# Moving one addition between engines, loading later layers' weights in the layer before, and reordering the slots of a pipelined kernel of four gated layers

**Profile.** How to read it: one execution, slowest core, us unless ns; L and a number is a source line. 1 busy time by engine, 2 the same in 40 slices (tenths; PEclk the granted TensorE clock), 3 DMA queues, 4 the chain that set the end, 5 groups by cost and what they waited for, 6 DMA issues and landing times. The chain is left out here.

```text
span 1097.2 us, 22531 instructions; the slowest of 8 cores (1075.9 to 1097.2 us)
## 1 busy us (share of the span) xinstructions
PE 955.5 (87%) x8061; PEld 666.0 (61%) x8061; DVE 752.2 (69%) x1584; ACT 695.2 (63%) x1928; POOL 362.0 (33%) x344
## 2 busy tenths in 40 slices
PE   4899998599997678999999999999999999856785
PEld 2556666246675245667666666666777777644553
DVE  4545553435664787898898888988878778433565
ACT  2565655248875565777777777777766777522564
POOL 2512232112342235443543454444354334210000
PEclk9899999689999888999999999999888888766998
DMA  7000000500000464434542572653445222015000
GB/s 208 24 1 1 1 1 2 164 1 1 2 1 14 131 154 109 109 52 81 148 93 49 96 141 46 121 126 49 79 101 122 45 53 66 9 44 160 1 1 6
DMA packets 36358, 71.70 MB, mean 65 GB/s; under 512 B 10880, under 2 KB 16280, under 8 KB 36248
## 3 DMA queue, kind: packets, MB, share of 16 engines
q1 hardware_dynamic: 36248, 70.26, 28.1%
HBM read 51.11 MB, written 1.05 MB: 48 GB/s over the span
## 5 line engine op out<-in xcount | busy, mean ns | idle before, releaser
L2484 ACT ACTIVATE l2f_p<-ps,l2f_negmax 128x96 f32<-128x96 f32 x384 | 125.6, 340 | 54.8 <-DVE l2f_negmax L2223 54.0
L1910 PE MATMUL ps<-l2f_wqkv,l2f_xsT 128*128 128x512 f32 x288 | 150.3, 647 | 2.4 <-DMA l2f_b<-L_ffn_b_dram 1.4
L64 ACT ACT_TABLE_LOAD x109 | 139.8, 1283 | 6.4 <-PEq L37 3.9
L280 POOL TENSOR_TENSOR l_p<-l_p,l_rinv 128x256 f32<-128x256 f32 (+18 forms) x64 | 74.7, 1168 | 198.0 <-DVE l_rinv L274 198.0
L1752 POOL TENSOR_TENSOR l2f_cosd<-l2f_cosd,l2f_rn 128x1024 f32<-128x1024 f32 x48 | 91.3, 1901 | 139.3 <-DVE l2f_cosd L2216 139.3
L1796 POOL TENSOR_TENSOR l2f_p<-l2f_p,l2f_rinv 128x384 f32<-128x384 f32 x96 | 82.4, 858 | 71.4 <-DVE l2f_rinv L2231 71.4
L1947 PE MATMUL ps<-l2f_kT,l2f_qT 64*64 64x96 f32 x1536 | 90.2, 261 | 0.0
L1947 PEld LDWEIGHTS ps<-l2f_kT,l2f_qT 64*64 64x64 f32 x1536 | 71.1, 141 | 25.3 <-issue 25.3
L1910 PEld LDWEIGHTS ps<-l2f_wqkv,l2f_xsT 128*128 128x128 f32 x288 | 51.9, 201 | 47.1 <-issue 39.1
L2484 ACT ACTIVATION_READ_ACCUMULATOR l2f_p<-ps,l2f_negmax 128x1 f32 x384 | 78.4, 204 | 0.0
L1982 PEld LDWEIGHTS ps<-l2f_pT,l2f_vw 96*64 96x64 f32 x1536 | 55.3, 143 | 36.1 <-issue 27.7
(11 more groups left out here) (280 smaller groups left out, 2121.2 us busy)
## 6 DMA issues: line engine op xcount, KB each, us to landing
mamba_rows<-mamba_low_rank SPq DMA_DIRECT2D x64, 256.0 KB, 7.9
l2f_wqkv<-L_ffn_Wqkv_dram SPq DMA_DIRECT2D x18, 512.0 KB, 9.8
l2f_vw<-l2f_vt SPq DMA_DIRECT2D x24, 384.0 KB, 4.2
l_w<-L_w_dram SPq DMA_DIRECT2D x10, 768.0 KB, 11.3
l2f_vw<-l2f_vt SPq DMA_DIRECT2D x24, 256.0 KB, 3.6
l2f_wo<-L_ffn_Wo_dram SPq DMA_DIRECT2D x6, 512.0 KB
l2f_vw<-l2f_vt SPq DMA_DIRECT2D x18, 128.0 KB, 2.3
l2f_w<-L_ffn_W_dram SPq DMA_DIRECT2D x6, 344.0 KB
```

What stands on the lines that cost most here:

```text
L64: self.nc.scalar.preload_act_table_set(name)
L280: self.nc.gpsimd.tensor_tensor(self.p[:, n % self.bufs, :, 0:nk], self.p[:, n % self.bufs, :, 0:nk], self.rinv[:, n].unsqueeze(2).broadcas ...
L1910: ins = nc.tensor.matmul(g.ps[:, 2 * (k % 2) + hf], xsT[:, WINDOW + t * P:WINDOW + (t + 1) * P], wqkv[:, d % SLOTS, k * HD + hf * 512:k * ...
L2484: ins = nc.scalar.activation(p[:, i % 2, c], g.ps[:, 4, c * KW:(c + 1) * KW], ACT.Exp, bias=negmax[:, s, col:col + 1], accum_out=rowsum[:, ...
```

**Starting point.**

| what | value |
|---|---|
| median of 3 runs (lowest to highest) | 1089.74 us (1087.29 to 1090.34) |
| the profiled execution's own time; span of its slowest core, 3 | 1099.03 us; 1097.2 us |
| spans of the eight cores | 1075.9 to 1097.2 us |
| core 3, busy: PE, DVE, ACT, POOL | 955.5, 752.2, 695.2, 362.0 us |
| core 3, busy in 530 to 605 us (middle of the third stage): PE, DVE, ACT, POOL | 70.66, 65.18, 58.21, 34.72 of 75 us, granted clock 1.00 |
| core 3, the same in 755 to 830 us | 73.14, 61.86, 53.94, 32.62 of 75 us, granted clock 0.85 |
| DVE addition cosd + swp (128x1024), 48 of them | 59.1 us, 1230 ns each |
| POOL product cosd * inverse norm (128x1024), 48 of them | 91.3 us, 1901 ns each |

**Reference program.**

```python
xn = layernorm(x)
x = x + attention_like(xn) * silu(ffn_like(xn))
```

```python
q, k, v = split(shift_tokens(y) @ Wqkv[i], 3)
q = l2norm(q) * qs;  k = l2norm(k) * ksc
q = q * cos * scale + rotate_half(q) * sin * scale     # k likewise, with 1/scale
y = softmax(mask(q @ k_window.T * 8)) @ v_window @ Wo[i] + y
y = (a * gelu(gate)) @ W2[i] + b2[i] + y   # a, gate = split(layernorm(shift_tokens(y)) @ W1[i] + b1[i])
```

**Patch.**

- Layer norm: in the first and third stages the second normalization no longer reads xn. VectorE works out (1 + eps) * var + eps * eps beside var + eps, GpSimd takes both powers in one operation, and the twice-normalized tile is made from x. The third stage no longer transposes xn at its start.
- Loads: the second stage's weights (not its experts) are loaded during the first stage, the third stage's during the second. The first stage's loads are reordered and have semaphores of their own. The second stage clears no probability tile.
- Third stage: the addition cosd + swp moves to GpSimd; swp has two buffers; the floor of the squared norms is a tensor operand; the slots of all four engines have new orders, with the Mamba prologue up to five slots ahead of the tile. (The ScalarE slot, reordered in the same way, is left out below.)
- Fourth stage: the DRAM tile has the final layout, written by 8 strided stores from two queues and read by one load, in place of one store and 16 loads; experts of all but the first group are loaded after the keys.

Of the matrix-multiply slot only the new order is shown.

```diff
-        nc.vector.tensor_scalar(self.mv[:, :, 1], self.mv[:, :, 1], LN_EPS, None, ALU.add).then_inc(self.var_ready, 1)
+        nc.vector.tensor_scalar(self.var[:, 0], self.mv[:, :, 1], LN_EPS, None, ALU.add).then_inc(self.var_ready, 1)
+        if self.twice:
+            nc.vector.tensor_scalar(self.var[:, 1], self.mv[:, :, 1], 1.0 + LN_EPS, LN_EPS * LN_EPS,
+                                    ALU.mult, ALU.add).then_inc(self.var_ready, 1)
         dve.wait_ge(self.rstd_ready, 1)
...
+    def vector_again(self, dve, out, semaphore):
+
+        for n in range(NT):
+            self.nc.vector.tensor_scalar(out[:, n], self.g.x[:, n], self.mv[:, n, 0:1], self.rstd[:, 1, n:n + 1],
+                                         ALU.subtract, ALU.mult).then_inc(semaphore, 1)
+
     def tensor(self, pe):
         g = self.g
         if self.k == 0:
             pe.wait_ge(self.consts_loaded, 32)
+        elif self.k == 2:
+            return
         for n in range(NT):
             pe.wait_ge(self.xn_ready, n + 1)
...
-        pool.wait_ge(self.var_ready, 1)
-        self.nc.gpsimd.tensor_tensor(self.rstd[:], self.mv[:, :, 1], self.g.neghalf[:, 0:NT],
+        k = 2 if self.twice else 1
+        pool.wait_ge(self.var_ready, k)
+        self.nc.gpsimd.tensor_tensor(self.rstd[:, 0:k].rearrange("p k n -> p (k n)"),
+                                     self.var[:, 0:k].rearrange("p k n -> p (k n)"), self.g.neghalf[:, 0:k * NT],
                                      ALU.pow).then_inc(self.rstd_ready, 1)
...
+        if self.k == 2:
+            return
...
+    def loads(self, sp):
+        w = self.g.w
+        for dst, src in ((self.wg, w["L1_wg"]), (self.iota, self.g.c["iota"]), (self.bg, w["L1_bg"].partition_broadcast(P)),
+                         (self.b1, w["L1_b1"]), (self.b2, w["L1_b2"])):
+            sp.dma_start(dst, src).then_inc(self.router_loaded, 16)
+        for dst, src in ((self.wq, "L1_attn_Wq"), (self.wk, "L1_attn_Wk"), (self.bq, "L1_attn_bq"), (self.bk, "L1_attn_bk")):
+            sp.dma_start(dst, w[src]).then_inc(self.qk_loaded, 16)
+        for dst, src in ((self.wv, w["L1_attn_Wv"]), (self.bv, w["L1_attn_bv"].partition_broadcast(P)),
+                         (self.bo, w["L1_attn_bo"].partition_broadcast(P)), (self.wo, w["L1_attn_Wo"])):
+            sp.dma_start(dst, src).then_inc(self.v_loaded, 16)
+
...
+    def loads(self, sp):
+        w, c = self.g.w, self.g.c
+        self.load_queries_keys(sp, 0)
+        for dst, src in ((self.rope, "rope"), (self.band_f, "band"), (self.step_down, "step_down")):
+            sp.dma_start(dst, c[src]).then_inc(self.const_loaded, 16)
+        sp.dma_start(self.lnp, w["L2_ffn_ln"]).then_inc(self.const_loaded, 16)
+        sp.dma_start(self.m_ln, w["L2_attn_ln"]).then_inc(self.m_loaded, 16)
+        for u in range(2):
+            sp.dma_start(self.m_win[u], w[f"L2_m{u + 1}_Win"].rearrange("p (a b) -> p a b", b=P)).then_inc(self.m_loaded, 16)
+            for dst, n in ((self.m_wx, "Wx"), (self.m_wconv, "Wconv"), (self.m_wout, "Wout"), (self.m_vec, "vec"),
+                           (self.m_A, "Alog")):
+                sp.dma_start(dst[:, u], w[f"L2_m{u + 1}_{n}"]).then_inc(self.m_loaded, 16)
+        self.load_others(sp, 0)
+
...
-            for dst, src in ((null_kv[:, 0:DH], w["L0_attn_null_kv"][0]),
-                             (null_kv[:, DH:2 * DH], w["L0_attn_null_kv"][1]), (gamma[:], w["L0_attn_gamma"]),
-                             (wkv[:], w["L0_attn_Wkv"]), (wq[:], w["L0_attn_Wq"])):
+            for dst, src in ((gamma[:], w["L0_attn_gamma"]), (wkv[:], w["L0_attn_Wkv"]),
+                             (null_kv[:, 0:DH], w["L0_attn_null_kv"][0]), (null_kv[:, DH:2 * DH], w["L0_attn_null_kv"][1])):
                 sp.dma_start(dst, src).then_inc(attn_loaded, 16)
+            sp.dma_start(wq[:], w["L0_attn_Wq"]).then_inc(wq_loaded, 16)
             for i, n in enumerate(("L0_attn_q_scale", "L0_attn_k_scale")):
                 for half in range(2):
-                    sp.dma_start(qks[half * DH:half * DH + DH, i:i + 1], w[n]).then_inc(attn_loaded, 16)
+                    sp.dma_start(qks[half * DH:half * DH + DH, i:i + 1], w[n]).then_inc(scales_loaded, 16)
             sp.dma_start(consts[:, 0:P], g.c["spread16"]).then_inc(consts_loaded, 16)
             sp.dma_start(consts[:, P:P + QB], g.c["later16"]).then_inc(consts_loaded, 16)
-            sp.dma_start(wo[:], w["L0_attn_Wout"]).then_inc(consts_loaded, 16)
             mix.load_experts(sp, "L0")
+            sp.dma_start(wo[:], w["L0_attn_Wout"]).then_inc(wo_loaded, 16)
+            g.second.loads(sp)
...
-                ch.done(nc.vector.bn_stats(stats[:, n], g.xn[:, n]))
-            ch.join()
-            for n in range(NT):
-                ch.done(nc.vector.bn_aggr(mv[:, n], stats[:, n]))
-            ch.join()
-            nc.vector.tensor_scalar(mv[:, :, 1], mv[:, :, 1], LN_EPS, None, ALU.add).then_inc(var_ready, 1)
+            begin.vector_again(dve, xg, xg_ready)
             mix.begin_route(dve)
-            dve.wait_ge(attn_loaded, ATTN_LOADED)
-            nc.vector.tensor_scalar(qks[:, 2:3], qks[:, 0:1], qks[:, 1:2], SCALE, ALU.mult, ALU.mult).then_inc(qk_scale_ready, 1)
-            dve.wait_ge(rstd_ready, 1)
-            for n in range(NT):
-                nc.vector.tensor_scalar(xg[:, n], g.xn[:, n], mv[:, n, 0:1], rstd[:, n:n + 1],
-                                        ALU.subtract, ALU.mult).then_inc(xg_ready, 1)
-            dve.wait_ge(consts_loaded, CONSTS_LOADED)
-            nc.vector.tensor_copy(spread[:], consts[:, 0:P])
-            nc.vector.tensor_copy(later[:], consts[:, P:P + QB]).then_inc(masks_ready, 1)
             ch = Chain(dve, dve_step)
...
             nc.vector.tensor_scalar(ss[:, 0, 0:KC], ss[:, 0, 0:KC], 1e-24, None, ALU.max).then_inc(ss_ready, 1)
+            dve.wait_ge(scales_loaded, 64)
+            nc.vector.tensor_scalar(qks[:, 2:3], qks[:, 0:1], qks[:, 1:2], SCALE, ALU.mult, ALU.mult).then_inc(qk_scale_ready, 1)
+            dve.wait_ge(consts_loaded, CONSTS_LOADED)
+            nc.vector.tensor_copy(spread[:], consts[:, 0:P])
+            nc.vector.tensor_copy(later[:], consts[:, P:P + QB]).then_inc(masks_ready, 1)
...
             begin.sync(sp)
-            loads(sp)
+            mix.load_experts(sp, "L1")
+            g.third.loads(sp)
         @block.gpsimd
         def _(pool):
             begin.gpsimd(pool)
-            nc.gpsimd.memset(at.p[:], 0.0).then_inc(at.p_zeroed, 1)
...
+        sq = room.place([P, 2, HD])
+        swp = (room.place([P, HD]), g.xnT_s[:])
+        floor = room.place([P, HEADS])
+        cosd = room.place([P, 2, HD])
...
+            def rotate(m, k):
+                if real(m):
+                    pool.wait_ge(cos_ready[k], m + 1)
+                    pool.wait_ge(read_out[k], m + 1)
+                    nc.gpsimd.tensor_tensor(cosd[:, k], cosd[:, k], swp[k], ALU.add).then_inc(summed[k], 1)
...
             def slot(m):
-                m_sum(m - 3, 1)
-                scale(m - 2, 0)
-                m_sum(m - 2, 0)
-                scaled_rotary(m - 2)
+                scale(m - 2, 1)
                 unit_length(m - 1, 0)
-                inverse_deviation(m - 3)
-                scale(m - 2, 1)
-                add_bias(m - 3)
                 scale(m - 2, 2)
+                rotate(m - 1, 1)
                 unit_length(m - 1, 1)
                 scale(m - 2, 3)
-                m_deviation(m + 1)
+                scaled_rotary(m - 1)
+                scan_sum(m - 3, 1)
                 scan_sum(m - 2, 0)
-                scan_sum(m - 2, 1)
+                scale(m - 1, 0)
+                m_sum(m + 1, 1)
+                rotate(m, 0)
+                m_sum(m + 1, 0)
+                add_bias(m - 2)
+                inverse_deviation(m - 2)
...
             def slot(m):
+                shift(m - 2)
+                o_product(m - 2)
                 project(m, 2)
+                pv(m - 1, 0)
+                m_turn(m + 5)
+                turn_xn2(m - 2)
+                scores(m - 1, 3)
+                m_steps(m, 0)
+                gates(m - 2)
+                turn_qk(m, 0)
+                turn(m - 1, 1)
+                halves(m - 2)
+                turn(m - 1, 2)
+                pv(m - 1, 1)
+                feed(m - 2)
+                pv(m - 1, 2)
+                m_steps(m, 1)
+                turn_y(m + 1)
+                m_project(m + 1, 0)
                 m_project(m + 1, 1)
                 turn_qk(m, 1)
                 turn(m - 1, 3)
+                project(m + 1, 0)
                 scores(m, 0)
+                project(m + 1, 1)
+                pv(m - 1, 3)
+                scores(m, 1)
                 m_low_rank(m + 1, 0)
                 mix(m - 1)
+                turn(m, 0)
                 scores(m, 2)
+                m_low_rank(m + 1, 1)
...
-                nc.vector.tensor_scalar(ss[:, k], ss[:, k], 1e-24, None, ALU.max).then_inc(ss_ready[k], 1)
```

(161 more changed lines are left out.)

348 lines of the change are left out of this document (149 added, 199 removed).

**Predicted.** The prediction took TensorE as the limit in the middle of the third stage, VectorE close behind. Fewer waits there and the four stage starts gave 8 + 4 + 5 + 6 + 2 = 25 us, from 1089.7 to 1065 us, range 1044 to 1086.

**Effect.** New time over old: 1.0277, so slower.

The changed kernel is slower. Its median was 1123.48 us (10 runs) against 1091.43 us of the kernel before in the same runs; the ratio is 1.0277, 95% interval 1.0238 to 1.0316. (Both sets hold runs in which one die's clock fell; the ratio leaves them out, and by it the changed kernel takes about 1120 us where the kernel before takes 1089.) The forecast was 1065 us, faster.

The account below looks back on a forecast made before the run.

Parts of the forecast that it names:

- Stage starts save 4 + 5 + 6 + 2 = 17 us: Starts of the four stages: less TensorE idle time, about 4 us in the first, 5 second, 6 third, 2 fourth.
- Taking 59.1 us off VectorE shortens TensorE's waits: Third stage: 48 additions leave VectorE; TensorE gains 8 of the 18.0 us of waits that VectorE ends.
- GpSimd's addition at 1.9 us, "0.7 us later each": Third stage: 48 more GpSimd passes of about 1.9 us; a tile's queries and keys come 0.7 us later each.
- New orders "wait in worse places": Third stage, case for slower: new slot orders move waits to worse places, within 1 us more per slot over 24 slots.
- the counter-case: Third stage: later queries and keys, stretched VectorE passes, worse waits; 1 us per slot, 1097 us; chance of slower 0.10.
- The cap of 18 us: Third stage: TensorE's gain from the moved additions cannot exceed its 18.0 us of waits ended by VectorE.
- TensorE as the limit, and the last third paced by the clock: Middle of third stage: TensorE 70.7 of 75 us busy, later 73.1 at clock 0.85; last third paced by clock, not waits.

**Why the prediction was wrong.**

Main cause: the third stage takes 24.9 instead of 22.6 us a tile, 52.4 us over the stage on one core, and that is more than the stage starts save. Both changes inside that stage cost time, the move of the addition to GpSimd and the new slot orders. Device time by kernel, with TensorE from the first to the last y of the stage (mean of eight cores); all four have the changed loads, layer norms and keys:

| slot orders, addition on | time | first to last y | TensorE busy | TensorE idle |
|---|---|---|---|---|
| of before, VectorE | 1071.7 us | 522.4 us | 482.2 us | 40.2 us |
| of before, GpSimd | 1106.9 us | 555.0 us | 491.1 us | 63.9 us |
| new, VectorE | 1133.3 us | 583.2 us | 503.7 us | 79.6 us |
| new, GpSimd (the change) | about 1120 us | 569.9 us | 503.7 us | 66.1 us |

Moving the addition in the orders of before costs 35 us, taking the new orders without the move 62 us. Together they cost about 48 us (1.0277 and 0.9838 of 1089 us), less than the new orders alone: VectorE's and GpSimd's new orders fit the moved addition, but the orders as a whole do not pay. Had the change kept to the first row of the table, it would have been 1.6% faster instead of 2.8% slower.

- Stage starts save 4 + 5 + 6 + 2 = 17 us: right in the sum, by luck in part. With the orders of before and the addition on VectorE the kernel took 1071.7 against 1089.2 us, 17.4 us less. By stage, in the mean of the cores of the profiled executions, the first gave 2.5 us, the second 6.6 us, the third up to its first y 1.5 us (7.9 us in the changed kernel, whose new orders start the Mamba prologue earlier), and the end after the last y some 3 us. That makes about 14 us; the rest of the 17.4 is that the slowest core no longer lags as much: the cores lay 8 to 15 us apart before and 2 to 3 us after.
- Taking 59.1 us off VectorE shortens TensorE's waits, capped at 18 us, 8 us taken: wrong, and this is the step that failed. It took an engine's busy time as if it were independent of what the other engine does. With the addition on GpSimd in the old orders VectorE's busy time did not fall at all, 750.1 us both times. The floor of the squared norms, a pass over 16 values, rose from 427 to 1294 ns in the mean (41.6 us over 48), and the first Mamba product gave 9.6 us more, because they wait until GpSimd's pass ends: 47 of the 48 floors ended within 0.08 us after one. The floor stands in the chain to the inverse norm. In the changed kernel it is the Mamba passes that wait (the first product 40.8 us instead of 22.6), and VectorE's busy time fell by 13.6 us of the 59. The Trainium skill, page "SBUF — State Buffer", section "Who interferes with whom", says that the port pair which VectorE and GpSimd share is an exclusive lock, that a VectorE instruction with two SBUF inputs contends with a GpSimd instruction that reads SBUF, and that the order of issue decides which of them is blocked. The trace agrees: the floor ended 0.04 us after the addition it had run into.
- GpSimd's addition at 1.9 us, "0.7 us later each": under-sized. It took 2.35 us when undisturbed and 2.80 us (median) for the keys in the changed kernel, against 1.23 us on VectorE. In the new orders the later arrival was not the price: with the keys' addition back on VectorE the kernel took 1.0313 of the time before, no gain over the changed 1.0277. In the orders of before it may have a part: TensorE then waited 9.7 us for GpSimd's product between 460 and 900 us, where it had no such wait with the addition on VectorE. How the 35 us divide between the later product and the blocked VectorE passes is not shown.
- New orders "wait in worse places": this stood only in the counter-case, priced at 1 us a tile with a tenth of the chances, and the sum had no term for it, which is the second step that failed. It is the larger of the two causes when taken alone. With TensorE's and ScalarE's new orders on top of VectorE's and GpSimd's old ones the kernel took 1141.8 us, 70 us more, and between 460 and 900 us TensorE waited 42.5 us for VectorE's copies of the transposed probabilities, where no such wait was listed before. A list of steps in a diff was read as neutral, because no duration in it changes; its waits can't be bounded by the waits of the old order. The cap of 18 us held only for gains.
- TensorE as the limit, and the last third paced by the clock: half right. The lower granted clock before (0.81 in 800 to 900 us) was a matter of cores 2 and 3 in the profiled run; the other six stayed at 1.00 there, busy for 94% of the stretch. But the forecast had no lower clock as a consequence of the change, and there was one. On core 6 TensorE's busy time over the whole span rose from 931.0 to 957.1 us, and the granted clock fell from 0.946 to 0.919. From the first to the last y, 21.5 of the 47.5 us between the first and the last row of the table are TensorE busy for longer, the other 26 us are idle time.

One place in the changed kernel shows how the parts meet (core 6). GpSimd's addition for the keys runs, the Mamba product that VectorE's new order has there takes 2.83 us instead of 0.68, the copy of the transposed probabilities comes behind it, and TensorE waits 2.98 us for that copy. Toward the end of that wait the clock falls to the lower of its two levels (1.2 instead of 2.4 GHz; 0.50 from 603 to 609 us), and four transposes take 1.06 us where the same four take 0.60 us at the full level.

```profile
598.71 2.80 POOL L1811 TENSOR_TENSOR room<-room,xnT_s 128x1024 f32<-128x1024 f32 x1
...
599.22 2.83 DVE L1518 TENSOR_TENSOR mamba_dBx<-mamba_rows,mamba_dtx 128x512 f32<-128x512 f32 x1
...
602.44 0.67 DVE L2280 COPY l2f_pT<-ps 96x512 f32<-96x512 f32 x1
...
603.26 1.06 PE L2023 MATMUL ps<-ident,l2f_p 128*96 128x128 f32 x4 [2.98 <-DVE l2f_pT L2280]
...
609.67 0.60 PE L2023 MATMUL ps<-ident,l2f_p 128*96 128x128 f32 x4
```

Between 500 and 900 us TensorE of this core had six waits of 2.95 to 3.25 us, and with each, from about its end on, the clock was at the lower level for 3 to 7 us. In the kernel before, its longest wait in 460 to 900 us was 1.3 us and the clock stayed at 1.00 from 500 to 900 us.

What stays open: which steps of TensorE's and ScalarE's orders carry the cost. Putting the scores ahead of the 1.9 us projections gave 20 of the 70 us back where VectorE had its old order, and cost about 36 us in the changed kernel; putting the transposes of probabilities apart changed nothing (1.0460 against 1.0504, intervals that overlap). Open is also what the lower clock alone costs, since no run changed the clock and left the waits as they were: in the run with TensorE's and ScalarE's new orders and the addition on VectorE the clock stayed at 1.00 from 500 to 900 us, and the kernel was still 70 us slower by idle time.

**What to carry to other kernels.**

Work moved from VectorE to GpSimd is worth its time only minus what VectorE then waits in its other passes: look which passes run beside the moved one, small ones on the chain above all, and count them as ending with GpSimd's pass. In a pipeline of in-order engines at 94% of the limiting one, a reordering is a change with a price of its own and often the larger one; time it apart from the moves it is meant for, and take the orders of all engines as one thing. Compare TensorE's busy time of the same work on the same core, not only its idle time: a few longer waits can come with a lower granted clock, and then the work itself takes longer. Savings at stage starts deserve a kernel of their own; here their sum could be read off the trace, their single terms only to within 5 us.

**What the runs showed of the hardware.**

- A GpSimd addition of two 128x1024 float32 tiles took 2.35 us where a product with a broadcast operand of 16 values took 1.90 us.
- A 16-value VectorE pass took 0.17 us when GpSimd was idle and up to 2.36 us beside it (changed kernel, minimum and maximum), and stands in the profile as busy, so a busy share hides such waits. The same pass with a constant in place of the second tensor (kernel before) took 0.17 to 1.26 us, and 24 of its 48 ended within 0.08 us after GpSimd's product: the second tensor operand was not what made it wait.
- TensorE's granted clock stayed at 1.00 between 500 and 900 us where its waits were 1.3 us at most and it was busy for 94% (kernel before, core 6), and also where they were 1.6 us at most and it was busy for 84% (new orders on TensorE and ScalarE only, addition on VectorE). With six waits of about 3 us it was 0.93 to 0.97 by 100 us (changed kernel). With that mix and the addition on GpSimd the clock was 0.93 to 0.97 too (core 1), though the longest wait listed was 1.8 us; what makes it fall stays open.
- GpSimd's clearing of a tile also held VectorE back. In the kernel before, at the start of the second stage (core 6), two normalizing passes of 0.34 us each took 3.57 us together and ended with the clearing (198.16 + 3.51 = 201.67, 198.25 + 3.57 = 201.82); the change removes the clearing, and the four passes take 1.11 us.

```profile
198.16 3.51 POOL L1196 MEMSET l_p<- 128x4096 f32 x1
198.25 3.57 DVE L129 TENSOR_SCALAR xn<-x,l_n_mv,l_n_rstd 128x128 f32<-128x128 f32 x2 [1.12 <-POOL l_n_rstd L149]
```
